# The last top layer with the activations stationary, and the output leaving from 128 partitions

## The chip, the cores and the metric

One core of one Trainium2 chip runs the kernel. The metric is the device time in microseconds (us) of one execution. TensorE (PE, with its weight loads shown apart as PEld), VectorE (DVE), ScalarE (ACT), GpSimd (POOL) and SyncE (SP) run side by side and meet at semaphores. Transfers are issued by SP, ACT and POOL and done by 16 DMA engines.

## The reference

A recommendation tower for 2048 rows. Each row gathers 32 embeddings of 16 numbers; three compressed-interaction layers follow, and their sums go with 16 dense features through a small perceptron with one output.

```python
x0 = xk = e                                        # (2048, 32, 16), gathered from 32 tables
for W in (W0, W1, W2):                             # to 64 maps each
    xk = relu(einsum('bmd,bhd,mhk->bkd', x0, xk, W))
    outs.append(sum(xk, axis=2))
h = concatenate([z, dense_ctx], axis=1)            # z: the outs, 192 columns
h = maximum(h @ W_top1 + b_top1, 0.0)              # to 512
h = maximum(h @ W_top2 + b_top2, 0.0)              # to 256
y = h @ W_top3                                     # to 1
```

Everything is float32.

## The kernel before

The rows go in 32 steps of 64. For each step and each of the three layers DVE and POOL multiply rotated copies of x0 with a replica of xk, 128 x 1024 numbers a tile, and PE contracts these products into a bank `acc` (line 486); this is nearly all of PE's work. ACT copies the replicas to PSUM (`fill`, line 387), evacuates `acc` (`evacuate`, line 407) and issues the transfers that replicate the evacuated layer over partitions (`load_x_rep`, line 398). SP issues the loads of the rotated copies and the weights.

Two steps make a block of 128 rows, and there are 16 blocks, c = 0 to 15. The perceptron of a block is spread over the units of later steps, in places written out by hand in each engine's loop: `top_fold01` and `top_fold2` (lines 524 and 532) sum over the 16 dimensions, `top_h1_mm` (540, 542) and `top_h2_mm` (550) are the two wide layers, with weights stationary and 128 rows streaming, and `top_y_mm` (557) is the last one. It contracts 256 numbers in two matmuls of 128; each float32 matmul shows in the trace as two weight loads and two matmul records, so that a block has four of each on line 557. All of these write `top_ps`, one bank of PSUM of [128, 4, 128], and ACT reads it between them: `h1_out` (421), `h2_out` (427), and `y_out` (434, 436), which copies y to `top_y` in SBUF and issues its transfer to `out` in DRAM. `top_written` and `top_read` keep the turns.

For blocks 0 to 13 `top_y_mm` stands in PE's program ahead of the last products of the unit (2, s, 1), s odd, and `y_out` in ACT's after the transfers of a later unit, with the next `fill` behind it. For block 14 it stands after the last unit: there `evacuate(2, 31)`, which the last block needs, is behind `y_out(14)` on ACT. Block 15 then runs alone: fold2, h1, h2, y, and `y_out(15)`; SP waits last for `out_written` (16 for each block).

Of the kernel before, what the change touches and what calls it, by code (L numbers as in the profile page):

```python
# [6 lines left out]
P = 128  # L7
BLOCK = P
# [121 lines left out]
def build(nc, dense_t, ids, row_base, tables, w0a, w0b, w1, w2, w_top1, b_top1, w_top2, b_top2, w_top3, out):  # L130
    F32, I32 = mybir.dt.float32, mybir.dt.int32
    ALU, ACT = mybir.AluOpType, mybir.ActivationFunctionType
# [7 lines left out]
    with ctx:  # L140
        def sb(name, shape, dt=F32):
            return ctx.enter_context(nc.sbuf_tensor(name, shape, dt))

        def pb(name, shape, dt=F32):
            return ctx.enter_context(nc.psum_tensor(name, shape, dt))

        def sem(name):
            return ctx.enter_context(nc.semaphore(name))
# [7 lines left out]
        wt3 = sb("wt3", [P, TOP2 // P, 1])  # L156
# [17 lines left out]
        top_z = [sb("top_z_even", [P, 2, BLOCK]), sb("top_z_odd", [P, 2, BLOCK])]  # L174
        top_h1 = sb("top_h1", [P, TOP1 // P, BLOCK])
        top_h2 = sb("top_h2", [P, TOP2 // P, BLOCK])
        top_y = sb("top_y", [1, BLOCK])

        acc = [pb("acc0", [P, BANK]), pb("acc1", [P, BANK])]
        x_ps = [pb("x_ps0", [P, STEP]), pb("x_ps1", [P, STEP])]  # L180
        top_ps = pb("top_ps", [P, TOP1 // P, BLOCK])
# [15 lines left out]
        top_written, top_read = sem("top_written"), sem("top_read")  # L197
        y_ready, out_written = sem("y_ready"), sem("out_written")
# [176 lines left out]
        def _(act):  # L375
# [54 lines left out]
            def y_out(c):  # L430
                act.wait_ge(top_written, TURN["y", c] + 1)
                if c > 0:
                    act.wait_ge(out_written, 16 * c)
                nc.scalar.activation(top_y[0:1, :], top_ps[0:1, 0, :], ACT.Copy).then_inc(top_read, 1)
                act.wait_ge(top_read, TURN["y", c] + 1)
                act.dma_start(out[:, c * BLOCK:(c + 1) * BLOCK], top_y[0:1, :]).then_inc(out_written, 16)

            fill(0)
            for n, (layer, s, g) in enumerate(UNITS):
# [21 lines left out]
                if (layer, g) == (1, 0) and s >= 5 and s % 2 == 1:  # L461
                    y_out((s - 5) // 2)
# [8 lines left out]
                if (layer, g) == (2, 1) and s % 2 == 1 and s >= 3:  # L471
                    if s == STEPS - 1:
                        h1_out(BLOCKS - 2)
                    h2_out((s - 3) // 2)
            y_out(BLOCKS - 2)
            evacuate(2, STEPS - 1)
            fold2_out(BLOCKS - 1)
            h1_out(BLOCKS - 1)
            h2_out(BLOCKS - 1)
            y_out(BLOCKS - 1)  # L480

        @block.tensor
        def _(pe):
# [70 lines left out]
            def top_y_mm(c):  # L554
                pe.wait_ge(top_read, TURN["y", c])
                for u in range(TOP2 // P):
                    ins = nc.tensor.matmul(top_ps[0:1, 0, :], wt3[:, u, :], top_h2[:, u, :],  # L557
                                           start=(u == 0), stop=(u == TOP2 // P - 1))
                ins.then_inc(top_written, 1)

            pe.wait_ge(w0_ready, 1)
            for layer, s, g in UNITS:
# [25 lines left out]
                if (layer, g) == (2, 1) and s % 2 == 1 and s >= 3:  # L588
                    if s == STEPS - 1:
                        top_h2_mm(BLOCKS - 2)  # L590
                    else:
                        top_y_mm((s - 3) // 2)
                vec_tiles(layer, s, g, ops - 1)
            top_y_mm(BLOCKS - 2)
            top_fold2(BLOCKS - 1)
            top_h1_mm(BLOCKS - 1)
            top_h2_mm(BLOCKS - 1)
            top_y_mm(BLOCKS - 1)


# [43 lines left out]
```

## Time and profile before

| what | us |
|---|---|
| median of 3 runs | 1233.87 |
| lowest and highest of them | 1233.51, 1235.52 |
| the profiled execution, its own time | 1233.03 |
| its span, first to last instruction | 1231.2 |
| PE busy | 1168.0 |
| DVE busy | 1116.4 |
| POOL busy | 950.3 |
| ACT busy | 257.4 |

The span is what the trace shows of the profiled execution; 1.8 us of its time lie around it. Busy times are of engines that work side by side and don't add up. The mean granted TensorE clock is 0.996 of full speed, which is the 2.4 GHz level for almost all of the span.

### The profile page before, as it was taken

What the parts mean: (1) busy time and instruction counts of PE and PEld (TensorE: products, weight loads), DVE (VectorE), ACT (ScalarE), POOL (GpSimd) and SP (SyncE); (2) the same over time, 40 slices, a digit from 0 to 9 for tenths busy, and PEclk for the clock granted to TensorE, in tenths of its full rate; (3) what the DMA queues carried; (4) which work ended last, traced back from release to release, by engine and by line L of the source; (5) the groups of instructions that cost most, each with busy time, mean ns of one, the idle gap of its engine ahead of it and who ended that gap; (6) DMA issues with size and microseconds to landing.
All of it is one profiled execution on the core that took longest, in us unless ns stands there. A gap on an engine that the chain in (4) does not pass through costs nothing.

```text
span 1231.2 us, 15642 instructions
## 1 busy us (share of the span) xinstructions
PE 1168.0 (95%) x6080; PEld 541.3 (44%) x6080; DVE 1116.4 (91%) x568; ACT 257.4 (21%) x401; POOL 950.3 (77%) x644
## 2 busy tenths in 40 slices
PE   0489999999999999999999999999999999999998
PEld 0123254453635445353544535344353544536354
DVE  0499999999999999999999999999999999999893
ACT  0112212212221221222221221222122222222211
POOL 6777888878887888878788887887878788783440
PEclk9899999999999999999999999999999999999999
DMA  4878656667655567755567765556775565676130
GB/s 101 267 255 260 201 162 199 196 228 235 191 186 154 197 216 234 230 174 175 172 200 226 235 215 163 181 175 214 231 234 187 155 192 183 225 234 218 48 69 1
DMA packets 107930, 234.50 MB, mean 190 GB/s; under 512 B 20208, under 2 KB 37760, under 8 KB 107856
## 3 DMA queue, kind: packets, MB, share of 16 engines
q1 hardware_dynamic: 54576, 162.14, 37.3%
q10 hardware_dynamic: 36896, 67.13, 19.1%
q0 software_dynamic: 16384, 4.23, 3.4%
q8 instruction: 48, 0.79, 0.3%
q14 instruction: 26, 0.21, 0.0%
HBM read 157.92 MB, written 8.40 MB: 135 GB/s over the span
## 4 chain that ended last, share of the span: by engine, by line
PE 82%; DVE 11%; issue 3%; DMA 2%; POOL 1%; ACT 1%; SPq 0%; ACTq 0%; DVEq 0%
PE acc L486 72%; DVE zv L338 10%; PE top_ps L550 3%; PE top_ps L532 2%; PE top_ps L524 2%; PE top_ps L540 1%; POOL emb L282 1%; PE top_ps L542 1%; DMA x_rep<-x_sb 1%; DVE x0t L348 1%; PE top_ps L557 1%; DMA rot<-x_rows 1%; DMA emb<-tables,idx 0%; ACT x_ps L387 0%; DMA x_rows<-x0t 0%
## 5 line engine op out<-in xcount | busy, mean ns | idle before, releaser
L338 DVE TENSOR_TENSOR zv<-x_ps,rot 128x2048 f32<-128x2048 f32 (+1 forms) x533 | 1099.1, 2119 | 70.7 <-PE acc L486 46.9
L486 PE MATMUL acc<-zv,w_sb 128*64 128x512 f32 x3296 | 762.3, 597 | 18.1 <-DVE zv L338 17.9
L282 POOL DMA_INDIRECT emb<-tables,idx x512 | 487.6, 952 | 142.2 <-issue 135.0
L296 POOL TENSOR_TENSOR zp<-rot,x_rep 128x1024 f32<-128x1024 f32 (+1 forms) x125 | 461.9, 3695 | 107.3 <-DMA x_rep<-x_sb 83.3
L486 PEld LDWEIGHTS acc<-zv,w_sb 128*64 128x64 f32 x3296 | 288.8, 137 | 420.0 <-issue 287.1
L387 ACT ACTIVATE x_ps<-x_rep 128x1024 f32<-128x1024 f32 x128 | 132.1, 1032 | 523.9 <-DVE zv L338 314.3
L486 PE MATMUL acc<-zp,w_sb 128*64 128x512 f32 x800 | 197.5, 592 | 0.0
L486 PE MATMUL acc<-zv,w 128*64 128x512 f32 x640 | 152.5, 601 | 39.6 <-DVE zv L338 39.6
L407 ACT ACTIVATE x_sb<-acc 128x512 f32<-128x512 f32 x96 | 57.3, 597 | 301.5 <-PE acc L486 301.1
L486 PEld LDWEIGHTS acc<-zp,w_sb 128*64 128x64 f32 x800 | 69.2, 137 | 102.4 <-issue 85.6
L486 PEld LDWEIGHTS acc<-zv,w 128*64 128x64 f32 x640 | 62.0, 139 | 109.6 <-issue 89.7
L387 ACT ACTIVATE x_ps<-quad 128x1024 f32<-128x1024 f32 x32 | 32.9, 1028 | 108.8 <-DVE zv L338 72.8
L550 PEld LDWEIGHTS top_ps<-top_h,wt 128*128 128x128 f32 x256 | 29.8, 191 | 13.6 <-issue 12.2
L524 PEld LDWEIGHTS top_ps<-x_sb,fold 128*64 128x64 f32 x512 | 33.0, 136 | 5.2 <-issue 0.6
L550 PE MATMUL top_ps<-top_h,wt 128*128 128x128 f32 x256 | 32.8, 281 | 1.2 <-ACT top_h L421 1.2
L532 PEld LDWEIGHTS top_ps<-x_sb,fold 128*64 128x64 f32 x256 | 28.8, 137 | 10.3 <-issue 8.7
L524 PE MATMUL top_ps<-x_sb,fold 128*64 128x128 f32 x512 | 33.0, 273 | 0.0
L532 PE MATMUL top_ps<-x_sb,fold 128*64 128x128 f32 x256 | 30.6, 273 | 1.3 <-ACT x_sb L407 1.3
L348 DVE STREAM_TRANSPOSE x0t<-emb 128x256 f32<-128x256 f32 x32 | 20.4, 638 | 11.2 <-DMA emb<-tables,idx 11.2
L421 ACT ACTIVATE top_h<-top_ps,bt 128x128 f32<-128x128 f32 x64 | 18.2, 373 | 8.8 <-PE top_ps L542 8.8
L540 PE MATMUL top_ps<-top_z_odd,wt 128*128 128x128 f32 x64 | 13.2, 287 | 0.5 <-ACT top_z_odd L416 0.5
L540 PE MATMUL top_ps<-top_z_even,wt 128*128 128x128 f32 x64 | 13.2, 287 | 0.0
(24 smaller groups left out, 103.0 us busy)
## 6 DMA issues: line engine op xcount, KB each, us to landing
rot<-x_rows SPq DMA_DIRECT2D x256, 512.0 KB, 6.6
x_rep<-x_sb ACTq DMA_DIRECT2D x256, 256.0 KB, 4.3
quad<-x_rows SPq DMA_DIRECT2D x32, 512.0 KB
emb<-tables,idx POOLq DMA_INDIRECT x512
x_rows<-x0t SPq DMA_DIRECT2D x128, 64.0 KB
w_sb<-w SPq DMA_DIRECT2D x2, 512.0 KB, 5.6
wt<-w_top SPq DMA_DIRECT2D x1, 512.0 KB, 7.7
wt<-w_top SPq DMA_DIRECT2D x1, 256.0 KB, 6.3
```

The costliest lines, as they stand in the source:

```text
L282: nc.gpsimd.indirect_dma_start(emb[s % EMBS][:, i, :], None, tables, bass.IndirectOffsetOnAxis(ap=idx[:, s, i:i + 1], axis=0)).then_inc(ga ...
L296: nc.gpsimd.tensor_tensor(out=zp[:, n % POOL_RING, 0:tiles, :], in0=rot[s % SETS][:, first:first + tiles, :], in1=bass.AP(x_rep[layer - 1] ...
L338: nc.vector.tensor_tensor(out=zv[:, n % RING, 0:tiles, :], in0=bass.AP(x_ps[unit % 2], 0, [[STEP, P], [0, tiles], [1, STEP]]), in1=rot[s % ...
L348: nc.vector.transpose(out=x0t[s % X0TS][:, :].rearrange("p (d b) -> p d b", d=DLOW), in_=emb[s % EMBS][:, :, :].rearrange("p f (h d) -> p ...
L387: nc.scalar.activation(x_ps[unit % 2][:, :], src, ACT.Copy).then_inc(x_ps_ready, 1)
L407: nc.scalar.activation(xs[layer][:, s % 2, :], acc[GROUP[layer, s] % 2][:, :], ACT.Relu).then_inc(evacuated, 1)
L421: ins = nc.scalar.activation(top_h1[:, t, :], top_ps[:, t, :], ACT.Relu, bias=bt1[:, t:t + 1])
L486: ins = nc.tensor.matmul(acc[bank][HID * ab:HID * ab + HID, :], weights, z[:, ab * BANK:(ab + 1) * BANK], start=first, stop=last)
L524: ins = nc.tensor.matmul(top_ps[HID * layer:HID * layer + HID, 0, :], fold[:, :], block_columns(layer, d), start=d == 0, stop=d == DLOW - 1)
L532: ins = nc.tensor.matmul(top_ps[0:HID, 2, :], fold[:, :], block_columns(2, d), start=d == 0, stop=d == DLOW - 1)
L540: nc.tensor.matmul(top_ps[:, t, :], wt1[:, 0, t * P:(t + 1) * P], top_z[c % 2][:, 0, :], start=True, stop=False)
L550: ins = nc.tensor.matmul(top_ps[:, u, :], wt2[:, t, u * P:(u + 1) * P], top_h1[:, t, :], start=(t == 0), stop=(t == TOP1 // P - 1))
```

## The change

The last layer's two operands change places. Before, the 128 x 1 piece of the weights is stationary and 128 rows of the activations stream through it, so that y lies in one partition as 128 numbers. After, a 128 x 128 piece of the activations is stationary and the weights' one column streams, so that y lies in 128 partitions as one number each. ACT copies 128 x 1 in place of 1 x 128, and the transfer to `out` starts from 128 partitions, 4 bytes each. No instruction changes its place in any engine's program, and no wait is added or taken away.

```diff
-        top_y = sb("top_y", [1, BLOCK])
+        top_y = sb("top_y", [P, 1])
...
-                nc.scalar.activation(top_y[0:1, :], top_ps[0:1, 0, :], ACT.Copy).then_inc(top_read, 1)
+                nc.scalar.activation(top_y[:, :], top_ps[:, 0, 0:1], ACT.Copy).then_inc(top_read, 1)
                 act.wait_ge(top_read, TURN["y", c] + 1)
-                act.dma_start(out[:, c * BLOCK:(c + 1) * BLOCK], top_y[0:1, :]).then_inc(out_written, 16)
+                act.dma_start(out[:, c * BLOCK:(c + 1) * BLOCK].rearrange("o b -> b o"), top_y[:, :]).then_inc(out_written, 16)
...
             def top_y_mm(c):
                 pe.wait_ge(top_read, TURN["y", c])
                 for u in range(TOP2 // P):
-                    ins = nc.tensor.matmul(top_ps[0:1, 0, :], wt3[:, u, :], top_h2[:, u, :],
+                    ins = nc.tensor.matmul(top_ps[:, 0, 0:1], top_h2[:, u, :], wt3[:, u, :],
                                            start=(u == 0), stop=(u == TOP2 // P - 1))
                 ins.then_inc(top_written, 1)
```

## Rows read from the trace of the kernel before

**Rows 1.** The page: busy time and share of the span, and the closing chain by engine
```profile
PE 1168.0 (95%) x6080; PEld 541.3 (44%) x6080; DVE 1116.4 (91%) x568; ACT 257.4 (21%) x401; POOL 950.3 (77%) x644
...
PE 82%; DVE 11%; issue 3%; DMA 2%; POOL 1%; ACT 1%; SPq 0%; ACTq 0%; DVEq 0%
```

**Rows 2.** Stretches: start and end, length, busy us of each engine, PEclk, DMA
```profile
1100.00:1200.00 100.00, 99.83 (x544) 49.99 (x540) 93.58 (x48) 21.30 (x32) 43.90 (x13) 1.00 0.39 115
```

**Rows 3.** Timeline around the matmuls of block 0's y: start, us, what
```profile
223.49 0.14 PEld L486 LDWEIGHTS acc<-zv,w_sb 128*64 128x64 f32 x2 [0.29 <-issue]
...
224.44 0.30 PEld L557 LDWEIGHTS top_ps<-top_h,wt 128*1 128x1 f32 x4 [0.81 <-issue]
224.44 0.60 PE L557 MATMUL top_ps<-top_h,wt 128*1 128x128 f32 x4
...
224.97 0.20 PEld L486 LDWEIGHTS acc<-zv,w_sb 128*64 128x64 f32 x4 [0.22 <-issue]
```

**Rows 4.** Groups by line: busy us, mean ns of one, idle before
```profile
L486 PEld LDWEIGHTS acc<-zv,w_sb 128*64 128x64 f32 x3296 | 288.8, 137 | 420.0 <-issue 287.1 <-DVE zv L338 59.8
...
L407 ACT ACTIVATE x_sb<-acc 128x512 f32<-128x512 f32 x96 | 57.3, 597 | 301.5 <-PE acc L486 301.1 <-ACT top_y L434 0.3
...
L550 PE MATMUL top_ps<-top_h,wt 128*128 128x128 f32 x256 | 32.8, 281 | 1.2 <-ACT top_h L421 1.2
L550 PEld LDWEIGHTS top_ps<-top_h,wt 128*128 128x128 f32 x256 | 29.8, 191 | 13.6 <-issue 12.2 <-ACT top_h L421 1.4
...
L557 PE MATMUL top_ps<-top_h,wt 128*1 128x128 f32 x64 | 9.6, 272 | 0.7 <-ACT top_h L427 0.7
L434 ACT ACTIVATE top_y<-top_ps 1x128 f32<-1x128 f32 x16 | 4.3, 266 | 13.1 <-ACT x_sb L407 10.3 <-PE top_ps L557 1.6 <-issue 1.2
L557 PEld LDWEIGHTS top_ps<-top_h,wt 128*1 128x1 f32 x64 | 4.0, 82 | 13.9 <-issue 11.4 <-ACT top_h L427 1.7
```

**Rows 5.** Timeline of a block with 128-column weights: its first rows, its end
```profile
1205.67 0.30 PEld L540 LDWEIGHTS top_ps<-top_z_even,wt 128*128 128x128 f32 x2 [0.81 <-issue]
1205.67 0.49 PE L540 MATMUL top_ps<-top_z_even,wt 128*128 128x128 f32 x2
...
1207.34 0.39 PE L542 MATMUL top_ps<-top_z_even,wt 80*128 80x128 f32 x2
1207.65 0.20 PEld L486 LDWEIGHTS acc<-zv,w_sb 128*64 128x64 f32 x4
```

**Rows 6.** ACT's timeline at y_out of block 1 and of block 10
```profile
300.07 0.27 ACT L434 ACTIVATE top_y<-top_ps 1x128 f32<-1x128 f32 x1 [0.79 <-ACT x_sb L407]
300.36 0.22 ACTq L436 DMA_DIRECT2D out<-top_y  x1
301.66 1.03 ACT L387 ACTIVATE x_ps<-quad 128x1024 f32<-128x1024 f32 x1 [1.33 <-DVE zv L338]
...
953.98 0.21 ACTq L436 DMA_DIRECT2D out<-top_y  x1
954.89 1.03 ACT L387 ACTIVATE x_ps<-quad 128x1024 f32<-128x1024 f32 x1 [0.94 <-DVE zv L338]
```

**Rows 7.** The closing chain, two pieces of its end: start, us, what
```profile
1218.59 0.54 PE top_ps L557 x4
1219.13 0.02 issue
1219.15 0.28 ACT top_y L434
1219.43 0.02 issue
1219.45 0.21 ACTq L436
1219.66 0.04 issue
...
1219.77 0.61 ACT x_sb L407
...
1228.85 0.61 PE top_ps L557 x4
1229.46 0.02 issue
1229.48 0.27 ACT top_y L434
```

**Rows 8.** Timeline of the last transfer's issue
```profile
1229.78 0.21 ACTq L436 DMA_DIRECT2D out<-top_y  x1
```

**Rows 9.** Packets of the queues, from 1229 to 1232 us
```profile
q10 hardware_dynamic: 2, 0.00, 0.1%
```

**Rows 10.** SP's issues: the loads of weights, and the first write to DRAM
```profile
L252 SPq DMA_DIRECT2D w_mirror<-w0b x1: 432/432/432, 3.4 to 3.4; - x1
...
25.24 2.44 SPq L220 DMA_DIRECT2D x_rows<-x0t  x4
29.15 0.59 SPq L228 DMA_DIRECT2D quad<-x_rows  x1
```

**Rows 11.** DMA issues: count, KB each, us from issue to landing
```profile
wt<-w_top SPq DMA_DIRECT2D x2, 0.5 KB, 6.6
```

**Rows 12.** Issues of x_rep, 1150 to 1200 us: ns min/median/max; to landing
```profile
L398 ACTq DMA_DIRECT2D x_rep<-x_sb x12: 550/626/1261, 1153.1 to 1190.9; - x12
...
DMA to landing us min/median/max: 3.7/3.8/3.9
```

## The prediction

> **What bounds the kernel now.** The page comes first: PE is busy for 95% of the span and holds 82% of the chain that ended last, DVE 91% and 11% of the chain [rows 1]. The view of stretches sharpens that: from 1100 to 1200 us PE is busy for 99.83 of 100 us at a granted clock of 1.00, the 2.4 GHz level, and DVE for 93.58 [rows 2]. So in the middle a microsecond on PE is a microsecond of the result, and a little more work on ACT is none until it delays something. From about 1218 us DVE and POOL have nothing left, and the chain goes back and forth between PE and ACT: y of block 14, the evacuation of the last layer, then block 15 alone [rows 7]. There everything in the line counts, and behind the last instruction of ACT lies the flight of one transfer [rows 8]. The change touches 16 places, y of the 16 blocks: 14 of them in the full middle and 2 in the end.
>
> **PE, the four weight loads and four matmuls.** In block 0 the first weight load of line 557 starts at 224.44 and the next weight load of line 486 at 224.97, so that y costs PE 0.53 us [rows 3]. The last of the four matmuls ends at 225.04 and a matmul lasts 272 ns [rows 3, 4], so it starts at 224.77: (224.77 - 224.44) / 3 = 0.11 us a matmul, which is the streaming of 128 float32 columns. The load of one column takes 82 ns in the trace, of 64 columns 137, of 128 columns 191 [rows 4]. That is (191 - 82) / 127 = 0.86 ns a column over a latency of about 81, so a load of 128 columns keeps the array's loading path for 0.11 us, and one of one column for nearly nothing. What the change takes out of the streams, 127 columns, it puts into the loads.
>
> Whether loads hide behind streams is read where both are 128 wide. The block of h1 has 16 loads and 16 matmuls; its first load starts at 1205.67, its last matmul starts at 1207.34 + 0.39 - 0.27 = 1207.46, and the next load of line 486 follows at 1207.65 [rows 4, 5]. The first matmul's record holds the wait for its load: two matmuls take 0.49 us there against 0.39 in the last pair. So streaming starts at 1205.77, and the spacing is (1207.46 - 1205.77) / 15 = 0.112 us for a load and a matmul together. They overlap wholly, and a pair costs the longer of the two. After the change: 0.11 for the first load, which nothing hides (the first load of such a block starts only when PE has streamed what stands before it, 0.81 us of idle ahead of it against 0.29 between ordinary pairs [rows 3, 5]), three more at 0.112, a one-column matmul, and the gap of about 0.09 us to the next load, as now (224.77 + 0.11 = 224.88 to 224.97). That is 0.11 + 0.34 + 0.02 + 0.09 = 0.56 us against 0.53. The 0.02 for a one-column stream is my choice: no row shows one; above nothing, and below the 0.11 of 128 columns. Bounds for the block: if the first load could go ahead, 0.45 us; if each short matmul cost the full 0.11 on top of its load, 0.11 x 8 + 0.09 = 0.97 us. I take +0.02 for each of 16 places, +0.3 us; the bounds are -0.08 x 16 = -1.3 and +0.44 x 16 = +7.0 us.
>
> The Trainium skill (TensorE: Matmul & The Clock Gate, The mechanism) says that a weight load overlaps with matmuls in flight only when the row group differs. The pairs of the h1 block stay in the same rows and the trace does not agree: 0.112 us a pair, where load after stream would be 0.22. By that rule the new block would cost 4 x (0.11 + 0.02) + 0.09 = 0.61 us, 16 x 0.08 = +1.3 us in place of +0.3, and the whole sum would come to +2.1, 1236.0 us.
>
> **ACT's copy.** 512 columns take 597 ns and 128 columns 266 [rows 4], which is 0.86 ns a column, so one column should take 266 - 127 x 0.86 = 157 ns: -0.11 us a block. In the middle this is hidden, since ACT waits. In the end it counts twice, -0.2 us.
>
> **ACT's issue of the transfer.** It takes 0.21 us now [rows 6, 8]; the output of a block is one packet of data and one for the semaphore [rows 9]. Transfers with a row for each of 128 partitions take longer to issue: the weights' 0.43 on SP [rows 10], the replicas' 0.55 at least and 0.63 in the median on ACT [rows 12]. The new one has 128 pieces of 4 bytes, as simple as the first in pattern and on ACT's queue like the second. I take 0.60, so +0.39 a block; the bounds are +0.2 and +0.6. In the middle the work behind it is the next fill of x_ps, which starts at 301.66 and waits for DVE, 1.08 us after the issue ended at 300.58; in block 10 the room is 954.89 - 954.19 = 0.70 us [rows 6]. A net 0.28 fits there. Without that room it would be 14 x 0.28 = 3.9 us; what would be late next is the fill, then DVE's product, then PE.
>
> In the end of block 14 there is no room: the chain runs from the matmuls of y over the copy (0.28) and the issue (0.21) to the evacuation at 1219.77, and from there to fold2 [rows 7]. So +0.39 - 0.11 = +0.28 us there. The PE part of this piece stays as long as it is: its first load now takes 0.11 more to arrive and its last stream 0.11 less.
>
> **The last transfer.** From the start of its issue to the end of the span it is 1231.24 - 1229.78 = 1.46 us [rows 8]. The nearest row of a write to DRAM on all queues is the first write of x_rows: four issues in 2.44 us, so the last starts at about 27.08 (0.60 each), and SP is released at 29.15, 2.07 us later [rows 10]. Its pieces are 1 KB and there are 64; here there are 128 of 4 bytes. Against 1.46 that is +0.6, issue included; with the shorter copy +0.5 us. The bounds: +0.2 if only the issue grows as the weights' do; +2.3 if it lands as the replicas do (3.8 us [rows 12]); +5.1 if it lands as the two loads of 128 pieces of 4 bytes did, which took 6.6 us in the rush of loads at the start [rows 11]. Nothing else moves at the end, so I stay by the write to DRAM.
>
> **The sum.** +0.3 (PE) + 0.28 (block 14) + 0.5 (block 15) = +1.1 us. The profiled execution took 1233.03, so 1234.1 by its own time. That is 0.84 us under the median of the runs, 1233.87, so by the median I say 1235.0 us. A difference under 0.2%, 2.5 us, can't be told from no change with this kernel.
>
> **The rivals.** First, the small writes are slow (slower). 128 pieces of 4 bytes fall into 512 bytes of DRAM, eight on each of 16 queues, and the flight at the end is what everybody waits for. It decides from about 2 us more than now, a flight of 3.4 us from the issue on; as the replicas land the whole is +2.8 (1236.7), and as the 4-byte loads did +5.6 (1239.5). For it: no row here writes pieces under 1 KB to DRAM except the present single packet. Against it: DRAM is idle at that moment, and of the other 15 writes even block 14's has 10 us to land before anything waits for it (1219.45 to 1229.48 [rows 7]). The Trainium skill (DMA: Bandwidth & Descriptors, Specifications) says that below 512 bytes the DMA does a read-modify-write; no run here shows what one costs. I give this 12 in 100.
>
> Second, short matmuls don't pair with long loads (slower). If each load and its one-column matmul followed each other at their full record, 0.19 + 0.16 us, the block would take 4 x 0.35 + 0.09 = 1.5 us and the kernel +15 us, 1249. Nothing in the trace pairs that badly; 4 in 100, the milder +7 us included.
>
> Third, the shorter streams pay (faster). If the load of 128 columns were hidden entirely, only the gap and four short matmuls would be left, 0.53 - 0.17 = 0.36 us less in a block, 16 x 0.36 = -5.8 us and with the tail's +0.8 about 1228.9. Against it stands the 0.86 ns a column of the loads' own records, and that nothing can hide a load here, since the only streams between the loads are one column. 4 in 100.
>
> **How the numbers follow.** The forecast, nearly even with a tail longer by a microsecond, has 80 in 100. Its own range is from -0.8 (the first load goes ahead and the issue is cheap) to +2.5 us. The range reaches into the first rival, 1233.0 to 1237.2. Over 0.2% faster: the third rival, 0.04. Over 0.2% slower: most of the first, the second, and the upper end of the forecast, 0.15. The rest, 0.81, is no change.
>
> **What would show it.** In the profile after: weight loads of line 557 at about 191 ns and matmuls at 165; 0.56 us from the first load to line 486's next; the copy at 0.16 us; the issue near 0.6, and the fill behind it no later than now; queue 10 with 144 packets for each output and not 2; some 2 us from the last issue to the end. I am wrong if the block on PE leaves 0.45 to 0.65 us, if the fill behind `y_out` starts waiting for ACT, or if the last flight is over 3.4 us.

## The result and the profile after

The changed kernel takes 1240.73 us in the median of 6 runs (1239.01 to 1241.93) against 1233.89 for the kernel before (6 runs). The ratio is 1.0052, with a 95% interval from 1.0039 to 1.0065: slower by 0.5%, outside the range that was predicted, 1233.0 to 1237.2.

Its profiled execution has a span of 1237.9 us against 1231.2, 6.7 us more, and the totals of the page look almost alike.

The page, busy time of the engines and the closing chain by engine:

```profile
PE 1168.8 (94%) x6080; PEld 546.2 (44%) x6080; DVE 1116.5 (90%) x568; ACT 256.0 (21%) x401; POOL 950.2 (77%) x644
...
PE 81%; DVE 12%; issue 3%; DMA 1%; POOL 1%; ACT 0%; SPq 0%; ACTq 0%; DVEq 0%
```

No engine works more than 0.8 us longer than in [rows 1], but for the weight loads: they work 4.9 us longer, and the first experiment below shows that this is hidden. So the loss is a wait, and the first place to look is the end, where one transfer has nobody beside it. The timeline of the tail, y of block 14 and y of block 15:

```profile
1218.42 0.62 ACT L427 ACTIVATE top_h<-top_ps,bt 128x128 f32<-128x128 f32 x2 [8.72 <-PE top_ps L550]
1219.32 0.61 PE L557 MATMUL top_ps<-wt,top_h 128*128 128x1 f32 x4
1219.97 0.17 ACT L434 ACTIVATE top_y<-top_ps 128x1 f32<-128x1 f32 x1 [0.92 <-PE top_ps L557]
1220.17 0.34 ACTq L436 DMA_DIRECT2D out<-top_y  x1
1220.61 0.60 ACT L407 ACTIVATE x_sb<-acc 128x512 f32<-128x512 f32 x1 [0.47 <-ACT top_y L434]
...
1230.34 0.17 ACT L434 ACTIVATE top_y<-top_ps 128x1 f32<-128x1 f32 x1 [0.70 <-PE top_ps L557]
1230.54 0.34 ACTq L436 DMA_DIRECT2D out<-top_y  x1
```

From the start of the last issue to the end of the span it is 1237.9 - 1230.54 = 7.4 us; in [rows 8] it was 1.46. These 5.9 us are the loss. The answer on transfers for the stretch from 1231.0 to 1237.9 us shows when the queues were at work, in 40 slices of 0.17 us, and the packets:

```profile
DMA  0030000000000000000000000000000000000000
...
DMA packets 144, 0.00 MB, mean 0 GB/s; under 512 B 144, under 2 KB 144, under 8 KB 144
```

All 144 packets (128 pieces and 16 semaphore writes, in [rows 9] there were 2) are recorded in one slice, before 1231.6. After it nothing is recorded for 6 us, and SP waits. Its own waits name the transfer:

```profile
SPq L140 <- DMA out<-top_y: 90.0, 1, 90.0
```

In the kernel before this wait is 84.2 us long. So the DMA engines had handled the pieces at once, and their completion was reported six microseconds later. In the kernel before, the last packet ends at 1230.51, 0.73 us before the end of the span; here it ends at 1231.57, 6.3 us before. That is 5.6 of the 5.9 us.

The rest of the 6.7 us is small. From y of block 0 to y of block 14 it is 1219.32 - 225.11 = 994.21 us against 1218.52 - 224.44 = 994.08, so 0.13 us for 14 blocks. Block 0's y comes 0.67 us later than before, and that is a difference between executions: in the kernel before and the four experiments below that leave everything up to block 14's y alone it comes at 224.4, 225.0, 226.1, 226.2 and 229.2, and in the first experiment, with the swapped matmuls and no loss, at 227.0.

The view of line 557 and the timeline of block 0 answer to [rows 3, 4]:

```profile
L557 PEld LDWEIGHTS top_ps<-wt,top_h x64: 186/191/193, 225.1 to 1230.0; 128*128 128x128 f32 x64
L557 PE MATMUL top_ps<-wt,top_h x64: 249/250/272, 225.1 to 1230.0; 128*128 128x1 f32 x64
...
225.11 0.52 PEld L557 LDWEIGHTS top_ps<-wt,top_h 128*128 128x128 f32 x4 [0.81 <-issue]
225.65 0.20 PEld L486 LDWEIGHTS acc<-zv,w_sb 128*64 128x64 f32 x4
```

The loads last what 128 columns last elsewhere. PE's block of y takes 225.65 - 225.11 = 0.54 us, 0.01 more than before. And ACT in the middle, at y_out of blocks 1 and 11, answers to [rows 6]:

```profile
300.96 0.78 ACTq L436 DMA_DIRECT2D out<-top_y  x1
302.34 1.03 ACT L387 ACTIVATE x_ps<-quad 128x1024 f32<-128x1024 f32 x1 [1.41 <-DVE zv L338]
...
1026.86 1.40 ACTq L436 DMA_DIRECT2D out<-top_y  x1
1028.36 1.03 ACT L387 ACTIVATE x_ps<-quad 128x1024 f32<-128x1024 f32 x1 [1.53 <-DVE zv L338]
```

The issue takes 0.70 to 1.40 us beside the other loads. In most blocks the fill behind it still waits for DVE and starts 0.03 us after DVE's product ends. In blocks 6, 7, 10 and 11 it starts 0.06 to 0.15 us after it, each time 0.10 us behind the end of the issue: there it waits for ACT, by 0.12 us at most.

### The profile page after: what moved, and what is told of

It is laid out like the page before. It is cut to its first block, busy times and chain, and to the rows that moved or that the text cites. A ratio compares the mean times of both kernels' runs of the same rounds, so it can differ in the third digit from the quotient of the medians.

```text
span 1237.9 us, 15642 instructions
## 1 busy us (share of the span) xinstructions
PE 1168.8 (94%) x6080; PEld 546.2 (44%) x6080; DVE 1116.5 (90%) x568; ACT 256.0 (21%) x401; POOL 950.2 (77%) x644
## 4 chain that ended last, share of the span: by engine, by line
PE 81%; DVE 12%; issue 3%; DMA 1%; POOL 1%; ACT 0%; SPq 0%; ACTq 0%; DVEq 0%
PE acc L486 71%; DVE zv L338 11%; PE top_ps L550 3%; PE top_ps L532 2%; PE top_ps L524 2%; PE top_ps L540 1%; POOL emb L282 1%; PE top_ps L542 1%; DVE x0t L348 1%; PE top_ps L557 1%; DMA rot<-x_rows 1%; DMA x_rep<-x_sb 0%; DMA emb<-tables,idx 0%; DMA x_rows<-x0t 0%; DMA base<-row_base 0%
## 5 line engine op out<-in xcount | busy, mean ns | idle before, releaser
L557 PEld LDWEIGHTS top_ps<-wt,top_h 128*128 128x128 f32 x64 | 8.3, 190 | 13.1 <-issue 11.4
```

What stands on the lines that cost most here:

```text
L557: ins = nc.tensor.matmul(top_ps[:, 0, 0:1], top_h2[:, u, :], wt3[:, u, :], start=(u == 0), stop=(u == TOP2 // P - 1))
```

## Experiments

**The swapped matmuls without the small pieces.** The transfer is a row of the weights, so that the output holds no y.

```diff
-                act.dma_start(out[:, c * BLOCK:(c + 1) * BLOCK].rearrange("o b -> b o"), top_y[:, :]).then_inc(out_written, 16)
+                act.dma_start(out[:, c * BLOCK:(c + 1) * BLOCK], wt1[0:1, 0, 0:BLOCK]).then_inc(out_written, 16)
```

> The changed kernel with its last layer as it is (activations stationary, ACT copying 128 x 1), but each block's transfer to the output is one row of 512 bytes taken from a row of the weights, so the output holds no y. If the loss is all in the flight of the last transfer: PE's block of y and the copy cost nearly nothing, +0.0 to +0.5 us against before, ratio 1.000, and 1.5 us from the last issue to the end of the span. If the swapped matmuls or the copy carry part of it: +1 us or more, and a period of a block above 72.6 us.

Measured: 1234.62 us against 1234.54 (the kernel before, run again beside the experiments), ratio 0.9999 (0.9990 to 1.0008). The last issue starts at 1232.29 of a span of 1233.7 us, 1.4 us before the end. The swapped matmuls and the copy cost nothing that can be measured.

**The small pieces for blocks 0 to 14 only.**

```diff
+                if c == BLOCKS - 1:
+                    nc.scalar.activation(last_y[0:1, :], top_ps[0:1, 0, :], ACT.Copy).then_inc(top_read, 1)
+                    act.wait_ge(top_read, TURN["y", c] + 1)
+                    act.dma_start(out[:, c * BLOCK:(c + 1) * BLOCK], last_y[0:1, :]).then_inc(out_written, 16)
+                    return
...
-                    ins = nc.tensor.matmul(top_ps[:, 0, 0:1], top_h2[:, u, :], wt3[:, u, :],
+                    y, stationary, streaming = top_ps[:, 0, 0:1], top_h2[:, u, :], wt3[:, u, :]
+                    if c == BLOCKS - 1:
+                        y, stationary, streaming = top_ps[0:1, 0, :], wt3[:, u, :], top_h2[:, u, :]
+                    ins = nc.tensor.matmul(y, stationary, streaming,
```

> The changed kernel for blocks 0 to 14; block 15 alone has its last layer, its copy and its transfer as before (one row of 512 bytes). If only the transfer that everybody waits for costs: +0.2 to +0.8 us against before (the longer issue in block 14), 1.5 us from the last issue to the end. If the 15 transfers in pieces also cost where they are issued (ACT's queue, the DMA engines beside other loads): +3 us or more, with the loss spread over the blocks. Block 15's transfer could also wait for block 14's in flight: then its issue comes late.

Measured: 1235.15 us against 1234.54, ratio 1.0003 (0.9994 to 1.0012). The timeline of ACT at its end:

```profile
1230.25 0.27 ACT L436 ACTIVATE last_y<-top_ps 1x128 f32<-1x128 f32 x1 [0.69 <-PE top_ps L566]
1230.55 0.48 ACTq L438 DMA_DIRECT2D out<-last_y  x1
```

The span is 1232.1 us, so the flight is 1.55 us again. Fifteen transfers in pieces cost nothing that can be measured; block 14's had ten microseconds to land before the wait ahead of block 15's copy.

**The small pieces for the last transfer only**, with everything else as before the change. What they carry is a column of the activations and not y.

```diff
+                if c == BLOCKS - 1:
+                    act.dma_start(out[:, c * BLOCK:(c + 1) * BLOCK].rearrange("o b -> b o"), top_h2[:, 0, 0:1]).then_inc(out_written, 16)
+                    return
                 act.dma_start(out[:, c * BLOCK:(c + 1) * BLOCK], top_y[0:1, :]).then_inc(out_written, 16)
```

> The kernel before with one line changed: the transfer of block 15 alone leaves from 128 partitions in pieces of 4 bytes (a column of the second layer's activations, so these 128 outputs are not y). If the last flight is the whole loss: +5.5 to +6.5 us, ratio about 1.005, and 7 to 7.5 us from the issue to the end of the span. If the loss needs the swapped layer too: under +3 us.

Measured: 1240.5 us against 1234.54, ratio 1.0046 (1.0032 to 1.0060), that is +6.0 us where the changed kernel has +6.8, with intervals that overlap: one line gives the loss. The end in ACT's timeline, and the span:

```profile
1230.33 0.37 ACTq L437 DMA_DIRECT2D out<-top_h  x1
...
core 0: 1238.1 us, clock 0.994
```

That is 7.8 us of flight.

**What makes the flight long.** Two chains of transfers behind the last output of the kernel before, each with its own wait, so that the distance of two issues is issue, flight and waking together.

```diff
+            act.wait_ge(out_written, 16 * BLOCKS)
+            act.dma_start(bass.AP(probe, 0, [[128, 1], [1, 128]]), top_y[0:1, :], allow_slow_non_contiguous=True).then_inc(probed, 16)
+            act.wait_ge(probed, 16)
+            act.dma_start(bass.AP(probe, 0, [[1, 128], [1, 1]]), top_h1[0:128, 0, 0:1], allow_slow_non_contiguous=True).then_inc(probed, 16)
+            act.wait_ge(probed, 32)
...
```

> The kernel before, and behind its last output 16 transfers one after another, each waited for by ACT before the next is issued; they write to scratch and change no output. In order: a row of 512 bytes; pieces of 4 bytes side by side, 128, 64, 32, 16 of them; 128 pieces of 4 bytes 32, 64, 512 and 4096 bytes apart; 128 pieces side by side of 8, 32, 64 and 512 bytes; 128 pieces of 4 bytes into SBUF; 128 pieces side by side of 4 bytes again; the row again. From one issue to the next, theory A (pieces that share a short stretch of DRAM are served one after another): row 1.5 to 2 us; 128, 64, 32, 16 pieces side by side 7.5, 4.8, 3.3, 2.5 us; 64 bytes apart and more about 2.2; pieces of 64 and 512 bytes about 2.2; into SBUF about 2. Theory B (each small write costs, wherever it goes, eight on a queue): 7.5 us at every distance and the same with 8, 32 and perhaps 64 bytes, 2 us with 512; 16 pieces short. Theory C (anything under 512 bytes pays a fixed 6 us): 7.5 us for 16 pieces as for 128. Theory D (it is the 128 partitions at the source): SBUF as slow as DRAM, and 512-byte pieces too.

Measured, ACT's timeline of the first chain (each row's distance to the next row is its time):

```profile
1235.58 0.22 ACTq L484 DMA_DIRECT2D probe<-top_y  x1
1236.65 0.36 ACTq L486 DMA_DIRECT2D probe<-top_h  x1
1244.36 0.54 ACTq L488 DMA_DIRECT2D probe<-top_h  x1
1252.26 0.31 ACTq L490 DMA_DIRECT2D probe<-top_h  x1
1256.45 0.31 ACTq L492 DMA_DIRECT2D probe<-top_h  x1
1259.35 0.34 ACTq L494 DMA_DIRECT2D probe<-top_h  x1
1260.81 0.34 ACTq L496 DMA_DIRECT2D probe<-top_h  x1
1262.29 0.33 ACTq L498 DMA_DIRECT2D probe<-top_h  x1
1263.74 0.33 ACTq L500 DMA_DIRECT2D probe<-top_h  x1
1265.47 0.33 ACTq L502 DMA_DIRECT2D probe<-top_h  x1
1268.63 0.33 ACTq L504 DMA_DIRECT2D probe<-top_h  x1
1270.09 0.33 ACTq L506 DMA_DIRECT2D probe<-top_h  x1
1271.55 0.33 ACTq L508 DMA_DIRECT2D probe<-top_h  x1
1273.12 0.51 ACTq L510 DMA_DIRECT2D top_h<-top_h  x1
1274.88 0.33 ACTq L512 DMA_DIRECT2D probe<-top_h  x1
1282.18 0.24 ACTq L514 DMA_DIRECT2D probe<-top_y  x1
```

In the order of the program: the row of 512 bytes 1.07 us; 128, 64, 32 and 16 pieces of 4 bytes side by side 7.71, 7.90, 4.19 and 2.90; 128 pieces of 4 bytes at 32, 64, 512 and 4096 bytes distance 1.46, 1.48, 1.45 and 1.73; 128 pieces side by side of 8, 32, 64 and 512 bytes 3.16, 1.46, 1.46 and 1.57; into SBUF 1.76; 128 of 4 bytes side by side again 7.30. (By this measure the row takes 1.07 us; as the last transfer, measured to the end of the span, it takes 1.46 in the kernel before.) Theories B, C and D fall: the same 128 small pieces, from the same 128 partitions and in the same queues, take 1.46 us when they are 32 bytes apart. Theory A has the right sign but not the law, since 64 pieces should have been shorter than 128.

The chain also shows where the time lies. The answers on transfers from 1237.3 to 1238.3 us (128 pieces side by side) and from 1260.0 to 1261.0 (the same, 32 bytes apart), in slices of 0.025 us:

```profile
DMA  0000000036545320000000000000000000000000
...
DMA  0000000056454210000000000000000000000000
```

The packets take about 0.2 us either way. Side by side they are over at 1237.7 and the next issue comes 6.7 us later; 32 bytes apart they are over at 1260.4 and it comes 0.4 us later. The whole difference lies behind the last packet.

The second chain was to find the law.

> The kernel before with a second chain of 15 transfers behind its last output, to scratch, each waited for before the next. In order: the row of 512 bytes; 128 pieces of 4 bytes side by side; the same 128 in 16 groups of 8 (32 bytes), the groups 4096 bytes apart; 64 pieces in 16 groups of 4 (16 bytes), 4096 bytes apart; 128 pieces 8 bytes apart; 128 pieces 16 bytes apart; 128 side by side in another order, so that the pieces of one queue are 64 bytes apart and neighbours belong to 16 queues; 127 pieces side by side, 127 pieces 64 bytes apart, both for one queue if the count decides the queues; 16 pieces 32 bytes apart; 256 pieces of 4 bytes over 1 KB; 64, 32, 16 side by side again; the row again. Theory A1 (pieces that share 32 bytes wait for each other, whatever lies around): the groups 4096 bytes apart as slow as side by side, 7.5 us; 8 bytes apart 3.5, 16 bytes apart 2.2; 127 on one queue 7.5 too. Theory A2 (small pieces wait for each other over a longer stretch, 256 bytes or so, by about 0.1 us a piece): the groups 4096 bytes apart 2.2 us, 8 bytes apart about 4, 256 pieces over 1 KB about 7.5. Theory A3 (it takes several queues at one place): 127 on one queue short, 2.5 us or less, and another order slower than 7.5. If one queue alone pays as much at 64 bytes apart as side by side, it is the single queue's own pace for 127 pieces.

Measured, ACT's timeline of the second chain, its transfers in the order of the expectation:

```profile
1232.67 0.21 ACTq L484 DMA_DIRECT2D probe<-top_y  x1
1233.74 0.37 ACTq L486 DMA_DIRECT2D probe<-top_h  x1
1240.63 0.61 ACTq L488 DMA_DIRECT2D probe<-top_h  x1
1244.69 0.56 ACTq L490 DMA_DIRECT2D probe<-top_h  x1
1246.69 0.35 ACTq L492 DMA_DIRECT2D probe<-top_h  x1
1249.69 0.33 ACTq L494 DMA_DIRECT2D probe<-top_h  x1
1251.41 0.53 ACTq L496 DMA_DIRECT2D probe<-top_h  x1
1258.43 0.24 ACTq L498 DMA_DIRECT2D probe<-top_h  x1
1267.95 0.24 ACTq L500 DMA_DIRECT2D probe<-top_h  x1
1270.57 0.31 ACTq L502 DMA_DIRECT2D probe<-top_h  x1
1271.92 0.39 ACTq L504 DMA_DIRECT2D probe<-top_h  x1
1279.47 0.49 ACTq L506 DMA_DIRECT2D probe<-top_h  x1
```

Side by side 6.89 us; in 16 groups of 8 that are 4096 bytes apart 4.06; 64 in groups of 4 2.00; 8 bytes apart 3.00; 16 bytes apart 1.72; in the other order 7.02; 127 pieces side by side on one queue 9.52, and 64 bytes apart on one queue 2.62; 16 pieces 32 bytes apart 1.35; 256 pieces over 1 KB 7.55. The repeats of 64, 32 and 16 side by side, in rows left out, take 7.91, 3.88 and 2.68. Each chain ran once. Theory A1 falls with the groups (4.06, not 7.5), A3 with the single queue (9.5, not 2.5). A2 is right on the 256 pieces and wrong on the groups (4.06, not 2.2) and on the pieces 8 bytes apart (3.00, not 4). What both chains do show is an order by closeness: two 4-byte pieces in 64 bytes add nothing, four add 0.3 to 0.5 us to the whole transfer, eight 1.5 to 2.6, and sixteen 5.4 to 6.4 once there are 64 pieces or more. Taken from the last packet to the next issue, which leaves out how long the issue took, it is clearer still: 0.4 us for up to two pieces in 64 bytes (0.7 at 4096 bytes distance), 0.6 and 0.7 for four, 2.0 to 2.6 for eight, 5.6 to 6.7 for sixteen once there are 64 pieces or more.

Side by side the number of pieces counts too, but only up to 64: from the last packet on 16 take 1.7 to 1.9 us, 32 take 2.9 to 3.2, 64 take 6.5 and 6.6, and 128 and 256 stay near that (5.6 to 6.7 and 6.4). Over the 0.4 us of a spread transfer that is, as an estimate from these numbers, some 0.1 us for each piece up to 64, which is what A2 said for one stretch of 256 bytes.

Another order of the pieces changes little (7.02 against 6.89), though no run shows which piece belongs to which queue. One queue instead of all costs 1.1 us more at 64 bytes distance (2.62 against 1.48) and 2.6 side by side. No theory of mine gives all these numbers.

**The same small pieces, spread.** The changed kernel, the last transfer alone into scratch with 32 bytes from piece to piece.

```diff
+                if c == BLOCKS - 1:
+                    act.dma_start(bass.AP(spread, 0, [[8, BLOCK], [1, 1]]), top_y[:, :],
+                                  allow_slow_non_contiguous=True).then_inc(out_written, 16)
+                    return
```

> The changed kernel with one thing different: the transfer of block 15 puts its 128 pieces of 4 bytes 32 bytes apart, into scratch, so that the last 128 outputs are not written. If the loss comes from small pieces side by side: gone but for 0.4 us of issue and flight, +0.5 to +1.0 us against before, ratio 1.000 to 1.001, and 1.8 us from the last issue to the end of the span. If it comes from 128 small pieces as such: +6 us as in the changed kernel.

Measured: 1234.67 us against 1234.17, ratio 1.0004 (0.9995 to 1.0013); its last issue and its span:

```profile
1232.02 0.34 ACTq L438 DMA_DIRECT2D spread<-top_y  x1
...
die 0 (median of its cores): 1233.8 us, clock 0.995
```

A flight of 1.8 us: the loss is gone, with 128 partitions and 128 pieces of 4 bytes still there. That they go to scratch and not to the output is not what helps, since side by side in scratch they took 6.9 to 7.7 us in the chains.

**An attempt at a faster one.** In [rows 7] the evacuation waits behind y_out of block 14, a wait that neither kernel needs.

```diff
-            y_out(BLOCKS - 2)
             evacuate(2, STEPS - 1)
+            y_out(BLOCKS - 2)
```

> The kernel before with two calls in ACT's program exchanged: the evacuation of the last layer's last step ahead of y_out of block 14, which it waited behind. The bank is full at 1218.59 and the evacuation started at 1219.77; it then starts at about 1218.65 and ends at 1219.25, the copy of y follows to 1219.52, and fold2 of block 15 starts at about 1219.6 in place of 1220.41: -0.8 us, ratio 0.9994, within the interval. If the exchange holds back something else (the issue of the transfer now runs beside fold2): no change in the tail.

Measured: 1233.64 us against 1234.17, ratio 0.9994 (0.9985 to 1.0003). By its timeline the evacuation now goes first:

```profile
1219.34 0.63 ACT L427 ACTIVATE top_h<-top_ps,bt 128x128 f32<-128x128 f32 x2 [8.71 <-PE top_ps L550]
1220.36 0.60 ACT L407 ACTIVATE x_sb<-acc 128x512 f32<-128x512 f32 x1 [0.39 <-PE acc L486]
...
1230.63 0.21 ACTq L436 DMA_DIRECT2D out<-top_y  x1
```

From line 427 of block 14 to the last issue it is 11.29 us, where the kernel before has 1229.78 - 1217.62 = 12.16: the 0.87 us are there in the trace, and the medians, 0.5 us apart, can't be told from equal.

## Why the prediction was wrong

**The step that failed** is the last transfer: "Against 1.46 that is +0.6, issue included". It measured +5.9 us, and 7.4 us of flight, from the start of the issue to the end, against the 2.07 of the row that I took. The first write of x_rows goes to DRAM too, from SP's queue in place of ACT's (q1 and q10 in the profile) but over all 16 DMA engines as well, and I took its kind (a write to DRAM from many partitions) for what counts. What counts is how close the pieces lie: its pieces are 1 KB. The experiments show it: 128 pieces of 4 bytes land in 1.46 us at 32 bytes distance and in 6.9 to 7.7 side by side, and the changed kernel with its last pieces spread is back at the time before.

The rival was there, with its place and its point of decision, a flight of 3.4 us; its price by the 4-byte loads, +5.6 us in all, comes near the measured 6.8. But that agreement is luck: those loads took 6.6 us in the rush at the start, where loads of 256 and 512 KB issued just before them took 5.6 to 7.7 us as well, while this flight is long with nothing else in the queues. It had 12 chances in 100, and "DRAM is idle at that moment" spoke against the wrong thing. Where the only row with pieces of the right size gave a price ten times the one I chose, the range should have reached it.

**The size of the pieces** is not what costs. 128 pieces of 4 bytes 32 bytes apart and 128 pieces of 512 bytes take 1.46 and 1.57 us. The Trainium skill (DMA: Bandwidth & Descriptors, Specifications) says that below 512 bytes the DMA does a read-modify-write. No run shows whether one happens here; if it does, it costs no time by the size alone.

The Trainium skill (DMA: Bandwidth & Descriptors, Anatomy of one DMA) also says, of transfers that GpSimd issues, that most of the fixed cost is the wait until the last byte is confirmed in the target memory. These transfers are ACT's, and the trace agrees in one thing: the packets are over at 1231.6 and the end comes 6 us later. It doesn't show what is waited for, and the cost is not fixed here, since 508 or 512 bytes took from 1.07 to 9.52 us.

**PE** went as forecast: +0.01 us a block where I had +0.02, 0.13 us in 14 blocks, and a ratio of 0.9999 with the small pieces taken out. The 0.61 us a block that the prediction worked out for loads that don't overlap with streams is not what came: it was 0.54. Only the short matmul's record is off, 250 ns and not 165, and since a load of 128 columns comes every 0.11 us, that is hidden.

**ACT's copy** takes 171 ns (forecast 157). **The issue** takes 0.34 us in the quiet end, less than my 0.60, and 0.70 to 1.40 in the middle, well over the +0.6 that I gave as a bound. The room behind it did not hold everywhere: in four blocks the fill waited for ACT, one of the signs that I had named for being wrong, but by 0.12 us at most, and the 14 blocks together show +0.13. In the end of block 14 the copy and the issue together cost +0.04 us and not +0.28: from line 427 to the evacuation it is 1220.61 - 1218.42 = 2.19 us against 1219.77 - 1217.62 = 2.15.

**The sum**, remade with what was measured: 0.1 for PE, 0 for block 14, 5.9 - 0.1 for block 15, so +5.9 us, where the medians differ by 6.8 (by the interval 4.8 to 8.0).

**Still open** is why close small pieces are reported so late. The traces show packets at the queues and the semaphore, and nothing of the memory between them. The numbers look like writes to one place waiting for each other, but that is argued, not shown, and the groups at a distance don't fit a simple count.

## What to carry to other kernels

A transfer that everybody waits for is priced by its pieces and how they lie in DRAM, not by its bytes: 512 bytes in one piece took 1.1 us, and 512 bytes in 128 neighbouring pieces of 4 bytes 6.9 us or more. Such a form does no harm where the transfer has time to land (15 of 16 did here), so here it is the last one that has to leave as a row. And swapping the stationary and streaming operands of this narrow float32 layer gained nothing, 0.54 us a block against 0.53: 128 columns only moved from the stream to the weight load, and where both are 128 wide a pair came every 0.11 us, as long as one of them.

## What the runs showed of the hardware

- 128 writes of 4 bytes side by side in DRAM: 6.9 to 7.7 us from issue to the wait's end, though all packets are recorded within about 0.2 us: 5.6 to 6.7 us of it come behind the last packet. 32 bytes apart: 1.46 us, 0.4 us of it behind the last packet. Pieces of 32, 64 and 512 bytes side by side cost next to nothing more (1.46, 1.46, 1.57 us).
- 64 such pieces take no less than 128 (7.90 and 7.71 us), and 256 hardly more (7.55); 32 take 4.19, 16 take 2.90.
- 127 partitions went to one queue: the transfer shows 128 packets, one for the semaphore, where 128 partitions show 144. Apart by 64 bytes, its 127 pieces still needed only 2.62 us.
- The issue of the same transfer took 0.34 us with nothing else in the queues and 0.70 to 1.40 beside other loads.
- A float32 matmul of one column has a record of 250 ns, of 128 columns 272.
